# A graph-attention and mixture-of-experts layer on one core: the projections in two passes over normalised rows kept on chip

## The diff under test

`split_rows` and `xt_dram` are gone. `project` makes two passes. In the first, half of the normalising goes to ScalarE, the turned rows of all 16 chunks stay on chip (in the second half of V's memory, not yet written), and only the 8 score columns are multiplied, into PSUM. The scale of V comes from a bound (column norms of W, by one small product) in place of the maximum. After the factors, the second pass multiplies the kept rows by W, and VectorE multiplies E and F straight out of PSUM; ScalarE makes the high parts and VectorE the rests. The first 8 casts wait for chunks 8 to 15 of the first pass, the next 4 for the maximum over partitions. The first `raw` and `src` loads of `attend` are issued at the end of `project`, and the copy of x to `x1_dram` moves into `attend`, one eighth after every second step. The loops are unrolled.

```diff
 def project(...):
         @block.gpsimd
         def _(pool):
             make_identity(nc, pool, ident, s_id)
-            for k in range(2):
-                cast_rows(pool, adj, adj8, casts, k)
...
-            for k in range(2, EARLY):
+            for k in range(CASTS):
+                pool.wait_ge(s_xnD, min(NC, NC // 2 + k))
                 cast_rows(pool, adj, adj8, casts, k)
-            pool.wait_ge(s_top, H + 1)
+            pool.wait_ge(s_top, 1)
             nc.gpsimd.partition_all_reduce(gtop[:, :], top[:, :], P, RMAX).then_inc(s_gtop, 1)
+            for k in range(CASTS, EARLY):
+                cast_rows(pool, adj, adj8, casts, k)
         @block.sync
...
-            part = N // COPIES
-            for k in range(COPIES):
-                sp.dma_start(x1_dram[k * part:(k + 1) * part, :], x[k * part:(k + 1) * part, :]).then_inc(copied, 16)
...
             sp.wait_ge(s_sst, 16)
+            for c in range(2):
+                load_src(sp, s_dram, ahead, c, H)
+            sp.wait_ge(casts[0], 16 * CASTS)
+            for Q in range(len(ahead["raw"])):
+                load_raw(sp, adj8, ahead, Q)
         @block.vector
...
-                for t in range(TILES):
+                for t in range(HALF):
                     last = nc.vector.tensor_scalar(xn[k][:, t, :], xin[slot][:, t, :], meanvar[k][:, t, 0:1],
                                                    rstd[k][:, t:t + 1], ALU.subtract, ALU.mult)
-                last.then_inc(s_xn, 1)
-            def keep_scores(c, slot):
...
+                last.then_inc(s_xnD, 1)
+            for c in range(NC):
+                measure(c)
+                if c == 0:
+                    fold()
+                if c:
+                    normalise(c - 1)
...
+            nc.vector.tensor_copy(srcdst[:, :, :], psS[:, :, :]).then_inc(s_sd, 1)
+            nc.vector.tensor_reduce(top[:, :], dst.rearrange("p n h -> p h n"), AX, ALU.max).then_inc(s_top, 1)
...
+            def multiply(c):
+                dve.wait_ge(s_pp, c + 1)
...
+                for f, fac in enumerate((E, F)):
+                    if c >= 2:
+                        dve.wait_ge(s_lo[f], c - 1)
+                    fb = fac[:, c * TILES:(c + 1) * TILES, :].unsqueeze(3).broadcast_to([P, TILES, H, O])
+                    tt(prod(f, c)[:, :, :].rearrange("p t (h o) -> p t h o", h=H),
+                       projected(c).rearrange("p t (h o) -> p t h o", h=H), fb, ALU.mult).then_inc(s_prod[f], 1)
+            def low(c):
+                for f in range(2):
+                    dve.wait_ge(s_hi[f], c + 1)
+                    tt(rows_of(c, f, 1), prod(f, c)[:, :, :].rearrange("p t (h o) -> p t h o", h=H),
+                       rows_of(c, f, 0), ALU.subtract).then_inc(s_lo[f], 1)
+            for c in range(NC):
+                multiply(c)
+                if c:
+                    low(c - 1)
...
         @block.scalar
+            def normalise(c):
...
+                for t in range(HALF, TILES):
+                    last = nc.scalar.activation(xn[k][:, t, :], xin[slot][:, t, :], ACT.Identity,
+                                                bias=shift[k][:, t - HALF:t - HALF + 1], scale=rstd[k][:, t:t + 1])
+                last.then_inc(s_xnA, 1)
             def turned(c):
                 act.wait_ge(s_xps, c + 1)
+                nc.scalar.activation(xnT(c), psX[c % 2][:, :, :], ACT.Copy).then_inc(s_xT, 1)
-            def projected(c, slot, turn2):
...
+            for c in range(NC):
+                root(c)
+                if c:
+                    normalise(c - 1)
+                if c >= 2:
+                    turned(c - 2)
...
+            for c in range(NC):
+                for f in range(2):
+                    act.wait_ge(s_prod[f], c + 1)
+                    nc.scalar.activation(rows_of(c, f, 0), prod(f, c)[:, :, :].rearrange("p t (h o) -> p t h o", h=H),
+                                         ACT.Copy).then_inc(s_hi[f], 1)
         @block.tensor
...
+            def scores(c):
+                pe.wait_ge(s_xT, c + 1)
...
+                for t in range(TILES):
+                    for kd in range(KD):
+                        last = nc.tensor.matmul(psS[:, c * TILES + t, :], xnT(c)[:, kd, t * P:(t + 1) * P],
+                                                wsd[:, kd, :], start=(kd == 0), stop=(kd == KD - 1))
+            def products(c):
+                if c >= 2:
+                    pe.wait_ge(s_prod[1], c - 1)
+                for t in range(TILES):
+                    for kd in range(KD):
+                        last = nc.tensor.matmul(projected(c)[:, t, :], xnT(c)[:, kd, t * P:(t + 1) * P],
                                                 wext[:, kd, :], start=(kd == 0), stop=(kd == KD - 1))
                 last.then_inc(s_pp, 1)
+            for c in range(NC):
+                turn(c)
+                if c:
+                    scores(c - 1)
+            scores(NC - 1)
...
+            for c in range(NC):
+                products(c)
-def split_rows(nc, xt_dram, V, keep, N, H, O):
...
 def attend(...):
         @block.sync
...
                 if Q + RAWS < TOTAL:
                     turn(Q + RAWS)
+                if Q % 2 == 1 and Q // 2 < COPIES:
+                    at = slice(Q // 2 * part, (Q // 2 + 1) * part)
+                    sp.dma_start(x1_dram[at, :], x[at, :]).then_inc(s_copied, 16)
```

More of the change, by code:

```diff
@@ L29, with load_src, load_raw @@
 COPIES = 8
+def load_src(sp, s_dram, ahead, c, H):
+    rows = s_dram.rearrange("(u h) n -> u h n", u=1)[:, :, c * CH:(c + 1) * CH].broadcast_to([P, H, CH])
+    sp.dma_start(ahead["src"][c % 2][:, :, :], rows).then_inc(ahead["src_loaded"][c % 2], 16)
+def load_raw(sp, adj8, ahead, Q):
+    k = Q % len(ahead["raw"])
+    rows = adj8.rearrange("(c i) (l j) -> c l i j", i=CH, j=CH // 2)
+    loads = rows.shape[1]
+    sp.dma_start_transpose(ahead["raw"][k][:, :, :, :].rearrange("p b c r -> p b (c r)").bitcast(BF16),
+                           rows[Q // loads, Q % loads]).then_inc(ahead["raw_turned"][k], 16)
 def token_rows(rows):
@@ L68, in turns, with project @@
             step(i, slot)
-def project(nc, x, adj, adj8, casts, gnn_w, gnn_a, xt_dram, s_dram, x1_dram, copied, slots, filled, keep):
+def project(nc, x, adj, adj8, casts, gnn_w, gnn_a, s_dram, slots, filled, V, keep, ahead):
     N, D = x.shape
@@ L77, in project @@
     RING = 4
-    W1 = H * O + 2 * H
-    cE, cF, dsharp, ndst, E, F = (keep[name] for name in ("cE", "cF", "dsharp", "ndst", "E", "F"))
+    HO, G = H * O, 2 * H
+    HALF = TILES // 2
+    cE, cF, dsharp, ndst = (keep[name] for name in ("cE", "cF", "dsharp", "ndst"))
     with ExitStack() as ctx:
@@ L100, in project @@
         rstd = [sb(f"p_rstd{k}", [P, TILES]) for k in range(2)]
[L101 to L107, removed]
+        shift = [sb(f"p_shift{k}", [P, HALF]) for k in range(2)]
+        srcdst = sb("p_srcdst", [P, NT, G])
+        top = sb("p_top", [P, H])
+        gtop = sb("p_gtop", [P, H])
+        bound2 = sb("p_bound2", [P, 1])
+        bound = sb("p_bound", [P, 1])
         vinv = sb("p_vinv", [P, 1])
         alpha = sb("p_alpha", [P, 1])
+        E = sb("p_E", [P, NT, H])
+        F = sb("p_F", [P, NT, H])
         dE = sb("p_dE", [P, NT, H])
@@ L122, in project @@
         s_const = sem("p_const")
+        s_blank = sem("p_blank_row")
         s_fold = sem("p_fold")
+        s_sq = sem("p_w_squared")
+        s_norm = sem("p_w_norms_in_psum")
+        s_bnd2 = sem("p_bound_squared")
+        s_bnd = sem("p_bound_ready")
+        s_alpha = sem("p_alpha_steps")
         s_carry = sem("p_wait_carrier")
@@ L178, in _ @@
                          ).then_inc(s_a, 16)
[L179 to L184, removed]
-            part = N // COPIES
-            for k in range(COPIES):
-                sp.dma_start(x1_dram[k * part:(k + 1) * part, :], x[k * part:(k + 1) * part, :]).then_inc(copied, 16)
+            for c in range(1, NC):
+                if c >= RING:
+                    sp.wait_ge(s_xnD, c - RING + 1)
+                    sp.wait_ge(s_xnA, c - RING + 1)
+                sp.dma_start(halves(xin[c % RING]), x_v[c]).then_inc(s_x[c % RING], 16)
             sp.wait_ge(s_blank, 2)
             sp.dma_start(slots[0:CH, :].rearrange("(t p) f -> p t f", p=P), blank[:, :, :]).then_inc(filled, 16)
-            sp.wait_ge(filled, 16)
             sp.wait_ge(s_srow, 1)
@@ L205, in fold, with limit, scale, measure @@
                     for half in range(2):
-                        nc.vector.tensor_tensor(wprod[:, :, half, :], w3, arow[:, :, half, :],
-                                                ALU.mult).then_inc(s_fold, 1)
+                        tt(wprod[:, :, half, :], w3, arow[:, :, half, :], ALU.mult).then_inc(s_fold, 1)
                     dve.wait_ge(s_fold, 3 * k + 2)
-                    nc.vector.tensor_reduce(wext[:, k, H * O:W1].rearrange("p (s h) -> p h s", s=2),
+                    nc.vector.tensor_reduce(wsd[:, k, :].rearrange("p (s h) -> p h s", s=2),
```

(147 more changed lines are left out.)

245 lines of the change are left out of this document (76 added, 169 removed).

## The program it belongs to

```python
x = x + gnn(layernorm(x), W, a, adj)      # x (8192, 256), adj (8192, 8192) int32, 0 or 1
x = x + ffn(layernorm(x), ...)            # 8 experts, the best 2 of each token; not touched

def gnn(x, W, a, adj):                    # W (4, 256, 64), a (4, 128)
    xt = einsum('ni,hio->hno', x, W)      # the projections, 4 heads of 64
    src = einsum('hnf,hf->hn', xt, a[:, :64])
    dst = einsum('hnf,hf->hn', xt, a[:, 64:])
    e = leaky_relu(src[:, :, None] + dst[:, None, :], 0.2)
    attention = softmax(where(adj > 0, e, -inf), axis=2)
    return einsum('hij,hjf->hif', attention, xt)   # heads side by side
```

## Where the time went without the edit

| | |
|---|---|
| time, median of 3 runs | 3157.29 us |
| the profiled execution: its own time | 3157.88 us |
| its span in the trace | 3156.2 us |
| mean granted TensorE clock | 0.921 |
| busy: TensorE, VectorE, ScalarE, GpSimd | 2637.9, 2512.4, 2393.9, 606.1 us |
| last instruction of `split_rows` on VectorE begins | 271.5 us |
| first matmul of `attend` begins | 295.4 us |

### One profiled run, no edit

How to read it: one execution, slowest core, us unless ns; L and a number is a source line. 1 busy time by engine, 2 the same in 40 slices (tenths; PEclk the granted TensorE clock), 3 DMA queues, 4 the chain that set the end, 5 groups by cost and what they waited for, 6 DMA issues and landing times. The chain is left out here.

```text
span 3156.2 us, 101189 instructions
## 1 busy us (share of the span) xinstructions
PE 2637.9 (84%) x44858; PEld 2563.9 (81%) x44858; DVE 2512.4 (80%) x3102; ACT 2393.9 (76%) x3841; POOL 606.1 (19%) x468
## 2 busy tenths in 40 slices
PE   1712999999999999999999999999967006999994
PEld 0512999999999999999999999999967005988984
DVE  1677999999999999999999999999965005777773
ACT  0335999999999999999999999999932004666662
POOL 1032000000000000000000000000000773666563
PEclk9966999999999999999999999999975557999997
DMA  9744667657676676666766767662231225888886
GB/s 132 236 132 79 84 86 109 87 83 92 93 94 91 95 97 88 96 84 94 103 84 94 104 81 94 92 92 40 43 81 34 100 101 151 183 178 186 178 187 168
DMA packets 434275, 341.54 MB, mean 108 GB/s; under 512 B 303948, under 2 KB 394196, under 8 KB 424788
## 3 DMA queue, kind: packets, MB, share of 16 engines
q1 hardware_dynamic: 382196, 213.85, 30.7%
q0 software_dynamic: 43200, 112.88, 30.2%
q10 hardware_dynamic: 8448, 8.39, 0.8%
HBM read 414.47 MB, written 158.76 MB: 182 GB/s over the span
## 5 line engine op out<-in xcount | busy, mean ns | idle before, releaser
L646 ACT ACTIVATE g_step<-g_src,dsharp 128x512 fp8e4<-128x512 f32 x3072 | 1897.7, 712 | 25.4 <-PE g_acc L805 23.8
L805 PE MATMUL g_acc<-V,g_B 128*128 128x130 f16 (+1 forms) x20480 | 1032.1, 210 | 132.5 <-DVE g_B L710 118.8
L805 PEld LDWEIGHTS g_acc<-V,g_B 128*128 128x128 fp8e4 x20480 | 1005.4, 98 | 137.1 <-issue 136.2
L805 PE MATMUL g_acc<-V,g_step 128*128 128x130 f16 (+1 forms) x20480 | 1035.8, 210 | 17.1 <-issue 16.7
L805 PEld LDWEIGHTS g_acc<-V,g_step 128*128 128x128 fp8e4 x20480 | 1008.5, 98 | 19.6 <-issue 19.3
L710 DVE TENSOR_TENSOR g_B<-g_step,g_A 128x2048 uint32<-128x2048 uint32 x256 | 586.0, 2289 | 12.6 <-issue 4.4
L716 DVE TENSOR_TENSOR g_step<-g_B,g_A 128x2048 uint32<-128x2048 uint32 x256 | 586.0, 2289 | 1.1
L689 DVE TENSOR_SCALAR g_step<-g_src,ndst 128x512 fp8e4<-128x512 f32 x1024 | 428.4, 484 | 77.2 <-PE g_acc L805 65.0
L44 POOL DMA_DIRECT2D adj_scratch<-in_adj x128 | 116.0, 907 | 1721.2 <-DVE g_B L710 1703.8
L1249 POOL DMA_INDIRECT x_scratch<-e_y,e_rows x156 | 299.5, 1920 | 205.7 <-ACT e_y L1285 141.5
L700 DVE TENSOR_SCALAR g_A<-g_raw 128x2048 fp8e4<-128x2048 fp8e5 x224 | 274.2, 1224 | 0.0
(11 more groups left out here) (162 smaller groups left out, 2180.3 us busy)
## 6 DMA issues: line engine op xcount, KB each, us to landing
adj_scratch<-in_adj POOLq DMA_DIRECT2D x128, 512.0 KB, 8.7
e_rows<-slot_scratch SPq DMA_DIRECT2D x39, 516.0 KB, 5.5
e_w1raw<-in_L_ffn_W SPq DMA_DIRECT2D x39, 512.0 KB, 5.8
e_w2raw<-in_L_ffn_W SPq DMA_DIRECT2D x39, 512.0 KB, 4.7
slot_scratch<-slot_scratch SPq DMA_DIRECT2D x38, 516.0 KB, 9.3
g_src<-src_scratch SPq DMA_DIRECT2D x16, 1024.0 KB, 11.7
p_xin<-in_x SPq DMA_DIRECT2D x16, 512.0 KB, 4.2
xt_scratch<-p_xto ACTq DMA_DIRECT2D x16, 512.0 KB, 4.3
```

The source lines that it names most:

```text
L646: last = nc.scalar.activation(step[Q % SETS][:, h, jj, :], src[c % 2][:, h, :], ACT.Sigmoid, bias=dsharp[:, QT * q + jj, h:h + 1], scale=S ...
L805: last = nc.tensor.matmul(acc[:, bank, at:at + hi - lo], mask[:, h, jj, t * P:(t + 1) * P], rows[:, lo:hi], start=(q == 0 and jj == 0 and ...
```

## Expected

The prediction took everything before the attention's first matmul as serial with the rest; its stretches put that matmul at 180 us, 115 us earlier. With 4 us given back, 3157 - 115 + 4 = 3046 us, 8 times in 10 within 3022 to 3084.

## Measured

The edit saved 3.0% of the run time.

The changed kernel takes 3062.69 us (median of 4 runs, 3060.42 to 3064.56) beside 3158.61 us of the kernel before on the same chip: a ratio of 0.9695, 95% interval 0.9681 to 0.971. That is 96 us less. The profiled execution has a span of 3061.4 us.

A forecast was written before the change was run, and what follows sets the result against it.

The forecast's parts named there:

- start to the first transposes: Start of the kernel, before the first pass: about 10 us.
- first pass, 16 chunks: First pass of project: VectorE's statistics, aggregates and half the normalising, with waits an estimated 3.8 us a chunk, 61 us.
- late loads of x: End of the first pass: casts let in from chunk 8 delay the last loads of x, 9 us added.
- factors: Between the two passes: the factors take 6 us.
- second pass: Second pass of project: VectorE's four operations, 4.9 us a chunk, 79 us, just above the 3.8 us TensorE needs.
- last column of V: After the second pass: the last column of V takes 4 us.
- filling of the attention: Before the first matmul of the attention: filling takes 11 us, now without the wait for src.
- given back by the copy of x: In the attention: the copy of x, pushed among the turned loads, may give back about 4 us.
- the strongest counter-case: Second pass at half TensorE clock, 120 us not 79, plus copies delaying turned loads some 80 us: about 3167 us; very unlikely.
- The splitting: Splitting of V: VectorE's subtractions, stretched to 2.92 us beside GpSimd before, become operations of about 1.22 us in the second pass.
- The loads ahead: Before the attention: the 11.4 us of waiting for src goes, the filling stays.

## Review

### Why the prediction was right, and where its sum was off

I forecast 3046 us within 3022 to 3084; the changed kernel takes 3062.7 us. The direction, and where the gain lies (nearly all of it before the first matmul of the attention), were right. The time was 17 us too early, mainly by one term of the sum: the first of the two passes, forecast at 61 us as VectorE's, took 81 us as TensorE's. The sum added up the stretches before that first matmul; the last of them, the filling, is the time from the last row of V to the first matmul, in which the first masks are made:

| stretch, us | forecast | measured | from |
|---|---|---|---|
| start to the first transposes | 10 | 15.3 | trace after |
| first pass, 16 chunks | 61 | 80.9 | its end at 96.2 us with all casts behind the pass, less 15.3 |
| late loads of x | 9 | 11.0 | end of the pass in the changed kernel, 107.1, less 96.2 |
| factors | 6 | 6.8 | trace after |
| second pass | 79 | 75.2 | trace after |
| last column of V | 4 | 2.4 | trace after |
| filling of the attention | 11 | 11.8 | trace after |
| first matmul at | 180 | 203.3 | trace after |
| given back by the copy of x | 4 | -3 | spans less first matmuls, before and after |

The first matmul was forecast 23 us too early. That the time is off by only 17 us is partly luck: the second pass came 4 us shorter than forecast, and the 4 us for the copy of x never showed, while the rest of the kernel ran 3 us shorter, which is no more than its executions differ by.

**The main cause of the gain.** Two things were taken away together: x no longer waits 60.9 us behind the casts, and the projections no longer go out to DRAM and back. With them the first matmul of the attention moved from 295.4 to 203.3 us. Re-timing the casts alone left the kernel before at 3158.6 us (ratio 0.9991), and with the copy of x re-timed as well it took 3140.5 us, 20 us less. The two passes with the rows kept on chip (and the copy of x and the first loads of the attention moved), but with the casts still first, took 3106.9 us, 54 us less than the kernel before; casts re-timed on top of that brought the remaining 42 of the 96 us. By the traces, the first matmul came 47 us earlier with the casts still first: 27 us up to the maximum over partitions (180.8 to 153.4 us), 9 us in making V (91.9 to 83.1 us) and 11 us between the last row of V and that matmul (22.7 to 11.8 us). Two of the terms are plain: the last is the 11.4 us of waiting for src, and VectorE's splitting no longer has GpSimd multiplying beside it. How the 27 us split between the skipped stores, the moved copy and the rest of the new first pass was not tried.

In the kernel before, re-timed casts cut the wait for x from 60.9 to 7.6 us, and the time came back in two places. One is the stores of the projections: one took 41.6 us to land among casts and the copy of x (26.3 us at most before), and ScalarE's idle time before its evictions grew from 58.5 to 92.0 us. The other is the end of a block with four casts under way: the next block began 20 us late, less than 1 us after the last cast had landed. In the changed kernel no projections go to DRAM, the last four casts are issued early in a block that lasts 80 us more, and the store of src, which still takes 22.2 us to land, is over long before it is needed. The runs do not show that the trip had to go for the casts' place to pay; a kernel that keeps it and lets the four casts land elsewhere than at the end of a block was not tried. I had laid the first 60 us and the splitting beside each other as two sums that add up; they did here, because the change removed both.

**The step that was mis-sized: the first pass.** I took 3.8 us a chunk, by what VectorE does, and gave no time for TensorE in this pass at all. Measured were 5.0 us, by what TensorE does: 8 transposes in 1.95 us and 16 instructions of 8-column products in 3.42 us, each group starting before the last has ended. In the kernel before, the same transposes took 1.09 us in the steady part, between products 264 columns wide. So narrow products had been taken as cheap and the clock as settled, since the granted clock read 1.00. It reads 1.00 in this pass too, and the durations say half: with the score products padded from 8 to 128 columns the transposes fell to 1.06 us, the pass from 81.6 to 49.9 us, and the kernel from 3053.0 to 3023.4 us (both with all first 8 casts behind the pass). That pass of 49.9 us is below my 61 us, so VectorE's 3.8 us a chunk was too high as well: its instructions in the pass sum to 45.2 us in the changed kernel, 2.8 us a chunk. So the strongest counter-case that I named, TensorE at half clock, did happen, but in the first pass and not in the second; there, four operations of 1.22 us on VectorE, begun 1.13 us apart, set 4.53 us a chunk, and TensorE with 3.72 us stayed below.

The Trainium skill (TensorE: Matmul & The Clock Gate, "The HAM clock gate", "What's actually happening") states that the throttled clock is the default and that activity releases it. This case's traces agree as far as they go: TensorE's first transposes take 1.94 us for eight in both kernels, and 1.09 us later only in the one with wide products beside them. Being busy by the profile was not enough, though: 20.0 of 20 us with 8-column products left the rate at half. The same page ("Seeing it yourself") warns that clock events in traces have been seen to be unreliable on this chip, which fits a column that reads 1.00 beside halved rates.

**The late loads of x.** I added 9 us for casts that delay them; they cost 11.0 us (96.2 to 107.1 us for the end of the pass). With all first 8 casts behind the pass the kernel took 3053.0 us, 10 us less than the changed kernel. The reasoning held.

**The splitting.** VectorE's subtractions fell from 2.92 us beside a multiplying GpSimd to 1.22 us, as I took them. The Trainium skill (SBUF — State Buffer, "SBUF: two separate sides") calls the port pair that VectorE and GpSimd share an exclusive lock; the 2.92 us beside the 1.22 us of the same operation agree, though no run here took GpSimd alone out of the kernel before. In these lines of the kernel before, GpSimd's multiplication ends at 268.25 us and the subtraction 1.1 us later, at 269.34 us:

```profile
265.62 2.63 POOL L412 TENSOR_TENSOR v_prodF<-v_xt,F 128x1024 f32<-128x1024 f32 x1 [2.48 <-DVE V L458]
266.42 2.92 DVE L458 TENSOR_TENSOR V<-v_prodE,V 128x1024 f32 x1
```

Making V took 91.9 us from the maximum over partitions to its last row before (180.8 to 272.7) and 82.8 us after (108.6 to 191.4), with a fourth VectorE operation in each chunk in place of GpSimd's.

**The loads ahead.** The wait of 11.4 us for src before the attention is gone (0.4 us), as forecast; the filling behind it, 11.8 us from the last row of V to the first matmul, stays.

**The copy of x** among the turned loads gave nothing back: from the first matmul to the end the kernel took 2860.8 us before and 2858.1 us after, and in the kernel before with late casts 2865.6 us with the copy early and 2863.6 us with it in the attention.

### What to carry to other kernels

A wait that ends on a DMA is worth its length only if what follows does not meet the same traffic: re-time one queue, then look for the stores, loads and ends of blocks that now stand behind it, before adding the wait to a sum. Look too at what is under way where a block ends. Keeping a tensor on chip can be worth more than its transfers: here it also took stores out of the traffic of the casts and the copy. And price narrow matmuls, and the transposes between them, from rows of a stretch that does equally narrow work, not from a stretch with wide products: where they come out at twice the time, try wider products, even of zeros.

### What the runs showed of the hardware

- A pass of TensorE can be busy 20.0 of 20 us and still run at half rate, with 8-column products and transposes; padding the products with zeros to 128 columns took 8 transposes from 1.95 to 1.06 us and 16 product instructions from 3.42 to 2.02 us, and four turning instructions behind the pass from 1.04 to 0.62 us. The clock column read 1.00 in both cases; here only durations of the same instruction told.
- All engines entered the next block 22.6 to 23.8 us after GpSimd had begun to issue four casting DMAs of 512 KB, in three runs with two placements, and less than 1 us after the last of the four had landed. What waits for them at the block's end was not tried by itself.
- The casts held other queues back: the 128 KB store of src landed in 2.5 us without them and in 21.3 us behind four of them.
